# Sums of squares moved from VectorE to GpSimd, with the steps of a Mamba2 scan reordered

## The edit

The sum over the channel blocks is made by three GpSimd additions (1024, 512 and 256 columns folded to 128) in place of VectorE's reduction. The product with ones is issued by TensorE after the states, not ahead of the second half of Y; it and the second output product of a step take banks of the XP rotation. VectorE does the first half of Y between the two convolutions, the second right behind them, and adds D*x to YD first, then multiplies YO by the growth in place of ebc, then adds the two. ScalarE casts the second chunk's high parts ahead of the last SiLUs.

The diff without the declarations of semaphores, the bank lookups and the feed-forward part:

```diff
@@ -205,19 +205,22 @@
 
         f_lowh, f_lowl, f_up = sem("f_lowh"), sem("f_lowl"), sem("f_up")
         f_silu, f_g, f_hi, f_lo, f_down = sem("f_silu"), sem("f_g"), sem("f_hi"), sem("f_lo"), sem("f_down")
-        s_aux = sem("s_aux")
+        s_aux, s_half4, s_half2 = sem("s_aux"), sem("s_half4"), sem("s_half2")
         f_s2h, f_s2l, f_end = sem("f_s2h"), sem("f_s2l"), sem("f_end")
         n_tile = table((b, o) for b in range(BATCH) for o in range(OT))
 
         def xp_order():
             order = []
             for t in range(LAST + 1):
+                w = step_units(t)[2]
                 for c in range(NC):
+                    if (t, c) == (LAST, 2):
+                        order += [("T", 0, kt) for kt in range(KT)]
                     order += [s for s in step_slices(t, c) if s[0] != "out"]
-            order += [("T", 0, kt) for kt in range(KT)] + [("A", 0, 0)]
+                    if c >= 2 and w is not None:
+                        order += [("ssq", w, c - 2), ("out", w, O_AT[c][1])]
             for b in range(BATCH):
-                if b:
-                    order.append(("A", b, 0))
+                order.append(("A", b, 0))
                 for o in range(OT):
                     order += [("w1", b, o), ("w3", b, o)]
                     if b == 0 and o == T_MID1:
@@ -236,13 +239,10 @@
                     if v is not None:
                         order += [("gram", v), ("btr", v)] if c == 0 else []
                         order += [("xt", v, c, 0), ("xt", v, c, 1)]
-                    states = [("st", v, c, 0), ("st", v, c, 1)] if v is not None and c + 1 < NC else []
-                    if c < 2:
-                        order += states
-                    elif w is not None:
-                        order += [("out", w, O_AT[c][0]), ("ssq", w, c - 2)] + states + [("out", w, O_AT[c][1])]
-                    else:
-                        order += states
+                    if c >= 2 and w is not None:
+                        order.append(("out", w, O_AT[c][0]))
+                    if v is not None and c + 1 < NC:
+                        order += [("st", v, c, 0), ("st", v, c, 1)]
             return order
 
         M = m_order()
@@ -331,9 +335,9 @@
             def load_growth(u, c):
                 b, g = batch_of(u), group_of(u)
                 if c > 1:
-                    sp.wait_ge(s_ye, n_ye[u, c - 1, 1])
+                    sp.wait_ge(s_y, n_y[u, c - 1, 1])
                 elif u:
-                    sp.wait_ge(s_ye, n_ye[u - 1, NC - 1, 1])
+                    sp.wait_ge(s_y, n_y[u - 1, NC - 1, 1])
                 rows = ecs[b, c, g * GH:(g + 1) * GH, :].rearrange("(k j) l -> j k l", j=2)
                 for j in range(2):
                     sp.dma_start(ebc[j * HD:(j + 1) * HD, :, :], rows[j].unsqueeze(0).to_broadcast([HD, CT, CHUNK])).then_inc(s_e, 16)
@@ -472,6 +478,18 @@
                 pool.wait_ge(s_yhi, n_yhi[w, c, h])
                 pool.tensor_tensor(yT_l[:, d, :, :], x_ch[:, w % 3, 4 * h:4 * h + 4, tok(c)], yT_h[:, d, :, :].bitcast(fp32),
                                    ALU.subtract).then_inc(s_ylo, 1)
+
+            def summed(w, c):
+
+                n = n_red[w, c]
+                pool.wait_ge(s_sq, n_sq[w, c, 1])
+                pool.tensor_tensor(sg[:, 0, :], sg[:, 0, :], sg[:, 1, :], ALU.add).then_inc(s_half4, 1)
+                pool.wait_ge(s_half4, n)
+                pool.tensor_tensor(sg[:, 0, 0:256], sg[:, 0, 0:256], sg[:, 0, 256:512], ALU.add).then_inc(s_half2, 1)
+                pool.wait_ge(s_half2, n)
+                if c >= 2 or w:
+                    pool.wait_ge(s_ssq, n_ssq[(w, 0) if c >= 2 else (w - 1, 1)])
+                pool.tensor_tensor(ssum[:, c % 2, :], sg[:, 0, 0:128], sg[:, 0, 128:256], ALU.add).then_inc(s_red, 1)
 
             def rstd(w, s):
                 pool.wait_ge(s_rs, n_rs[w, s])
@@ -512,12 +530,17 @@
                         advance(ahead_of(s))
                         if n == 0 and v is not None and c + 1 < NC:
                             decayed(v, c)
+                        if w is not None:
+                            summed(w, O_AT[c][n])
+                    if not ring and w is not None:
+                        summed(w, a)
+                        summed(w, z)
                     if not ring and v is not None and c + 1 < NC:
                         decayed(v, c)
                     if w is not None:
-                        rstd(w, c - 2)
                         y_low(w, z, 0)
                         y_low(w, z, 1)
+                        rstd(w, c - 2)
 
             pool.wait_ge(s_half, 1)
             for s in RING[:2]:
@@ -706,14 +729,13 @@
                     if follows is not None:
                         for q in range(4):
                             clamped(*follows, q)
+                if a is not None:
+                    y_high(w, z, 0)
+                    y_high(w, z, 1)
                 for k in waiting:
                     conv_silu(u, k)
-                if a is not None:
-                    y_high(w, z, 0)
                 if len(ring) <= 4 and follows is not None:
                     decays(*follows)
-                if a is not None:
-                    y_high(w, z, 1)
 
             def token_high(what, kt, src):
                 b = what[1]
@@ -869,20 +891,19 @@
             def y_half(u, c, h):
                 d = group_of(u) % 2
                 dve.wait_ge(s_ymm, n_ymm[u, c, h])
-                flat = YD[:].rearrange("p (k n) -> p k n", k=4)
+                grown = ebc[:, 4 * h:4 * h + 4, :]
+                if c:
+                    dve.wait_ge(s_y, n_y[u, c, h] - 1)
+                for n in range(4):
+                    k = 4 * h + n
+                    x = x_ch[:, u % 3, k, tok(c)]
+                    last = dve.scalar_tensor_tensor(ytmp[:, n, :] if c else x, x, cpar[:, d, PAR_D + k:PAR_D + k + 1], YD[:, tok(n)],
+                                                    op0=ALU.mult, op1=ALU.add)
                 if c:
                     dve.wait_ge(s_e, 32 * ((NC - 1) * u + c))
-                    dve.wait_ge(s_y, n_y[u, c, h] - 1)
-                    dve.tensor_tensor(ytmp[:], YO[:].rearrange("p (k n) -> p k n", k=4), ebc[:, 4 * h:4 * h + 4, :],
-                                      ALU.mult).then_inc(s_ye, 1)
+                    dve.tensor_tensor(grown, YO[:].rearrange("p (k n) -> p k n", k=4), grown, ALU.mult).then_inc(s_ye, 1)
                     dve.wait_ge(s_ye, n_ye[u, c, h])
-                    dve.tensor_tensor(ytmp[:], flat, ytmp[:], ALU.add).then_inc(s_yf, 1)
-                    dve.wait_ge(s_yf, n_yf[u, c, h])
-                    flat = ytmp[:]
-                for n in range(4):
-                    k = 4 * h + n
-                    dst = x_ch[:, u % 3, k, tok(c)]
-                    last = dve.scalar_tensor_tensor(dst, dst, cpar[:, d, PAR_D + k:PAR_D + k + 1], flat[:, n, :], op0=ALU.mult, op1=ALU.add)
+                    last = dve.tensor_tensor(x_ch[:, u % 3, 4 * h:4 * h + 4, tok(c)], ytmp[:], grown, ALU.add)
                 last.then_inc(s_y, 1)
 
             def state(u, c):
@@ -909,15 +930,9 @@
                 dst = x_ch[:, w % 3, k, :]
                 dve.tensor_tensor(dst, dst, sg[:, k % 2, :], ALU.mult).then_inc(s_yg, 1)
 
-            def reduced(w, c):
-                dve.wait_ge(s_sq, n_sq[w, c, 1])
-                if c >= 2 or w:
-                    dve.wait_ge(s_ssq, n_ssq[(w, 0) if c >= 2 else (w - 1, 1)])
-                dve.tensor_reduce(ssum[:, c % 2, :], sg[:].rearrange("p h (k n) -> p n (h k)", k=4), AX.X, ALU.add).then_inc(s_red, 1)
-
             def mean_square(w, s):
                 dve.wait_ge(s_ssq, n_ssq[w, s])
-                src = m_bank(("ssq", w, s))[:, 0:4].rearrange("p (c n) -> p c n", c=2)[:, :, 0]
+                src = xp_bank(("ssq", w, s))[:, 0:4].rearrange("p (c n) -> p c n", c=2)[:, :, 0]
                 dve.tensor_scalar(rst[:, 0, 2 * s:2 * s + 2], src, 1.0 / GC, EPS, ALU.mult, ALU.add).then_inc(s_rs, 1)
 
             def add_out(w, c):
@@ -969,20 +984,18 @@
                 else:
                     if len(ring) > 0:
                         taps(u, ring[0][2])
-                    if w is not None:
-                        reduced(w, O_AT[c][0])
+                    if v is not None:
+                        y_half(v, c, 0)
                     if len(ring) > 1:
                         taps(u, ring[1][2])
                     if v is not None:
-                        y_half(v, c, 0)
+                        y_half(v, c, 1)
                     if w is not None:
-                        reduced(w, O_AT[c][1])
                         mean_square(w, c - 2)
+                    if v is not None and c + 1 < NC:
+                        state(v, c)
+                    if w is not None:
                         add_out(w, O_AT[c][0])
-                    if v is not None:
-                        y_half(v, c, 1)
-                        if c + 1 < NC:
```

(39 more changed lines are left out.)

## The computation

```python
proj = hidden_states @ in_proj_w.T
gate, xBC, dt = jnp.split(proj, [INTER, INTER + CONV_DIM], axis=-1)
xBC = silu(causal_conv4(xBC))                     # x, Bm, Cm
# chunked scan over 4 chunks of 128 tokens
Ydiag = jnp.einsum('bchls,bcshp->bclhp', scores, xdt)
Yoff = jnp.einsum('bclhn,bchpn,bchl->bclhp', Cc, prev, jnp.exp(cs))
Y = (Ydiag + Yoff).reshape(Bsz, S, H, P) + x * D[None, None, :, None]
yg = y * jax.nn.silu(gate)
yg_g = yg.reshape(Bsz, S, NG, GROUP)
rstd = jax.lax.rsqrt(jnp.mean(jnp.square(yg_g), axis=-1, keepdims=True) + EPS)
out = (yg_g * rstd).reshape(Bsz, S, INTER) * norm_w
return out @ out_proj_w.T
```

## Where the time went without the edit

| what | value |
|---|---|
| median of 3 runs | 2153.5 us (2153.34 to 2154.23) |
| the profiled execution's own time | 2153.94 us |
| its span | 2152.1 us |
| TensorE busy | 1901.9 us (88%) |
| VectorE busy | 1453.8 us (68%) |
| ScalarE busy | 1308.6 us (61%) |
| GpSimd busy | 824.2 us (38%) |
| mean granted TensorE clock | 0.938 |

### Its profile

One profiled execution on the slowest core, in us unless ns is written; L12 is line 12 of the kernel. 1 busy time (PEld: TensorE's weight loads), 2 busy tenths in 40 slices (PEclk: granted clock), 3 DMA queues, 4 the chain that ended last, 5 costly groups with the idle time before them and its releaser, 6 DMA issues.

```text
span 2152.1 us, 27982 instructions
## 1 busy us (share of the span) xinstructions
PE 1901.9 (88%) x9936; PEld 1531.5 (71%) x9936; DVE 1453.8 (68%) x2124; ACT 1308.6 (61%) x2532; POOL 824.2 (38%) x632
## 2 busy tenths in 40 slices
PE   5588798989999898989898989898989888799897
PEld 4466677767777787777776777777767766677686
DVE  4477867786768677877778676868786877523212
ACT  4677657575757575767666666666766665323232
POOL 2122425243525252434433433444242523345353
PEclk9799999999999999999999999999999999999998
DMA  3325332342334232524152324332443242113342
GB/s 101 135 86 150 98 118 73 117 121 89 110 97 141 83 116 79 159 71 129 62 153 63 130 69 147 91 110 90 126 106 99 91 134 87 54 59 108 98 118 74
DMA packets 134249, 222.95 MB, mean 104 GB/s; under 512 B 11616, under 2 KB 65632, under 8 KB 125664
## 3 DMA queue, kind: packets, MB, share of 16 engines
q1 hardware_dynamic: 134112, 221.17, 34.1%
HBM read 215.88 MB, written 5.24 MB: 103 GB/s over the span
## 4 chain that ended last, share of the span: by engine, by line
PE 54%; DVE 22%; ACT 10%; issue 8%; DMA 4%; POOL 2%; SPq 0%; ACTq 0%; POOLq 0%; DVEq 0%
PE bank L1199 13%; PE bank L1201 12%; PE bank L1200 12%; PE bank L1259 5%; DVE ssum L916 4%; PE bank L1269 4%; DVE x_ch L822 3%; DMA raw<-w_stream 3%; PE bank L1253 3%; DVE x_ch L885 3%; DVE pm L867 3%; ACT pm L639 2%; PE bank L1236 2%; ACT sw_h L567 1%; DVE ytmp L876 1%
## 5 line engine op out<-in xcount | busy, mean ns | idle before, releaser
L437 POOL TENSOR_TENSOR sw_l<-raw,sw_h 128x512 fp32r<-128x512 f32 x334 | 463.3, 1394 | 871.8 <-ACT sw_h L567 871.6
L1199 PE MATMUL bank<-xT_h,sw_h 128*128 128x512 f32 x1336 | 550.9, 412 | 11.8 <-DVE x_ch L822 7.6
L1201 PE MATMUL bank<-xT_l,sw_h 128*128 128x512 f32 x1336 | 526.4, 394 | 0.0
L1200 PE MATMUL bank<-xT_h,sw_l 128*128 128x512 f32 x1336 | 526.3, 394 | 0.0
L822 DVE SCALAR_TENSOR_TENSOR x_ch<-bank,cpar,x_ch 128x511 f32<-128x511 f32 (+2 forms) x384 | 286.8, 747 | 66.0 <-ACT x_ch L615 57.0
L639 ACT ACTIVATE pm<-pm,gs 128x128 f32<-128x128 f32 x1024 | 321.3, 396 | 0.0
L1199 PEld LDWEIGHTS bank<-xT_h,sw_h 128*128 128x128 f32 x1336 | 255.5, 191 | 77.8 <-issue 17.2
L1200 PEld LDWEIGHTS bank<-xT_h,sw_l 128*128 128x128 f32 x1336 | 255.6, 191 | 56.6 <-issue 7.1
L1201 PEld LDWEIGHTS bank<-xT_l,sw_h 128*128 128x128 f32 x1336 | 254.4, 190 | 55.8
L615 ACT ACTIVATE x_ch<-bank,cpar 128x512 f32<-128x512 f32 x128 | 99.5, 777 | 268.7 <-PE bank L1201 267.8
L1199 PE MATMUL bank<-wo_h,yT_h 128*128 128x512 f32 x600 | 249.0, 415 | 7.7 <-POOL yT_l L473 7.7
(11 more groups left out here) (116 smaller groups left out, 2650.1 us busy)
## 6 DMA issues: line engine op xcount, KB each, us to landing
raw<-w_stream SPq DMA_DIRECT2D x352, 256.0 KB, 3.2
pm<-css SPq DMA_DIRECT2D x64, 1024.0 KB, 4.8
ebc<-ecs SPq DMA_DIRECT2D x96, 256.0 KB, 6.2
raw<-f_stream SPq DMA_DIRECT2D x92, 256.0 KB, 2.8
acc<-x_in SPq DMA_DIRECT2D x8, 256.0 KB, 4.3
gsd<-acc SPq DMA_DIRECT2D x2, 1024.0 KB, 4.4
gs<-gsd SPq DMA_DIRECT2D x16, 128.0 KB, 3.0
x_ch<-x_in SPq DMA_DIRECT2D x8, 256.0 KB, 5.2
```

The costliest lines, as they stand in the source:

```text
L437: pool.tensor_tensor(sw_l[:, d, :], src, sw_h[:, d, :].bitcast(fp32), ALU.subtract).then_inc(s_lo, 1)
L1199: pe.matmul(to, lh, rh, start=first, stop=False)
L1200: pe.matmul(to, ll, rh, start=False, stop=False)
L1201: return pe.matmul(to, lh, rl, start=False, stop=last)
```

## Timing with the edit

The kernel now needs 4.5% less time.

The changed kernel takes 2058.2 us (median of 4 runs, 2052.34 to 2062.51) against 2153.86 us for the kernel before, measured beside it: a ratio of 0.9546, with a 95% interval of 0.9512 to 0.9579. It is 4.5% faster. Its profiled execution took 2056.53 us, with a span of 2054.7 us.

What follows compares the result with a forecast made beforehand. TensorE was taken to set the scan's pace. The 106 us wait and some 65 us of clock made 171 us; with a good third returning as new waits, net about 105 us, thus 2048 us, range 1995 to 2120 us.

Steps and rivals of the forecast that it cites:

- TensorE sets the pace, and nothing is to be won in c = 0 and c = 1: In the scan's c = 0 and c = 1 steps TensorE is busy without a gap, 26.00 of 26 and 29.00 of 29 us.
- The whole wait of 106.2 us goes: TensorE's 31 waits for the product with ones, held by VectorE's reduction, 106.2 us in all, vanish entirely.
- VectorE's relief helps against the wait, beside GpSimd's sums and the late product: VectorE loses 64 reductions, 124 us in all; its c = 2 load falls from 21.7 to about 18 us, easing TensorE's wait.
- The clock shortfall after the wait comes back, 65 us in all: TensorE's granted clock, 0.88 in c = 2 and 0.93 in c = 3, recovers: about 4.4 us per unit over 15 units.
- A good third comes back as new waits at VectorE, for the scores above all: In c = 2 and 3, of 171 us a good third returns as new waits; diagonal products already wait for VectorE's scores.
- GpSimd's 64 sums take 157 us, and 20.4 us of work fit in a c = 2 step of 23 or 24 us: GpSimd pays 2.5 us per sum, 157 us in all; c = 2 then holds about 20.4 us of its work.
- The strongest way to a slower kernel: GpSimd's late low parts of yT hold TensorE some 5 us in each of 32 steps: 2200 us; chance of slower 0.11.

## Looking back

### Why the prediction was right, and which steps of it were wrong

The kernel before took 2153.9 us, the changed one 2058.2 us; 2048 us had been forecast. The way and the place of the gain were right. That the total came out only 10 us off was partly luck, since errors in its terms cancelled. The forecast had 106 us of waiting gone and 65 us of clock given back, less 66 us of new waits. Of the waiting 70 us went (106.2 to 36.5 us), TensorE's busy time for the same 9936 matmuls fell by 38 us (1901.9 to 1864.0 us), and 17 us came back as waits for the low parts of yT (7.7 to 25.1 us).

**The main cause.** TensorE stood before the product of the summed squares with ones, because the sum was not ready, and its granted clock fell after it. Two parts of the change act on this: the sums are made by GpSimd, and TensorE issues the product several us later, behind the second half of Y and the states. With the rest of the new order kept, the four combinations were measured (each ratio is to the kernel before as measured beside it, which has steps of 32.4 and 27.0 us):

| sums on | product | median, ratio | mean c = 2 | mean c = 3 |
|---|---|---|---|---|
| VectorE | early | 2125.7 us, 0.989 | 31.7 us | 26.7 us |
| VectorE | late | 1994.8 us, 0.930 | 25.7 us | 23.9 us |
| GpSimd | early | 2090.7 us, 0.974 | 32.4 us | 23.9 us |
| GpSimd | late (the change) | 2058.2 us, 0.955 | 29.8 us | 23.9 us |

In c = 3 either part alone takes the whole gain. In c = 2, the longer step, only the late place gains, and GpSimd's sums cost part of it. So the late place is the part that pays: it is worth 5.9% (131 us by the medians) with the sums on VectorE, and 2.0% (32 us) with the sums on GpSimd. All else in the new order, with the product early and the sums on VectorE, is worth 1.1%.

**The second half of the change works against the first.** Moving the sums from VectorE to GpSimd gained 1.0% in the old order (2124.9 us) and 1.5% in the new order with the product early, but with the product late it loses: 0.9546/0.930 = 1.026, 1994.8 us against 2058.2 us (63 us by the medians, 54 us between the profiled executions). Once the product is late, VectorE's sums cost TensorE 11.9 us of waiting, so that little is left for an emptier VectorE to win. With GpSimd's sums this wait is 36.5 us, and the wait for the low parts of yT, which come behind them in GpSimd's order, is 25.1 us in place of 11.0 us.

Step by step:

- *TensorE sets the pace, and nothing is to be won in c = 0 and c = 1.* Right: cut at the true step bounds the two steps took 24.3 and 28.2 us in the mean before, 24.3 and 28.3 us after. The window taken for c = 2 before began 3.8 us after the start of the step; c = 2 was 31.9 us long and not 28, so there was more to win there than the rows chosen showed.
- *The whole wait of 106.2 us goes.* Wrong in size. 36.5 us of it stayed, all in c = 2.
- *VectorE's relief helps against the wait, beside GpSimd's sums and the late product.* This step failed for the change as a whole. With the new order and all the sums left on VectorE the kernel takes 1994.8 us (ratio 0.930) and not 2058.2 us (0.955); VectorE's relief helps only while the product is early.
- *The clock shortfall after the wait comes back, 65 us in all.* Right for c = 3: the granted clock went from 0.94 to 1.00 and the step from 27.0 to 23.9 us. Wrong for c = 2, where it is 0.90 before and 0.91 after in the mean. In one such step TensorE stands 2.53 us, issues the two products with ones, which have two columns each, stands 0.94 us more, and the next dozen matmuls start 0.43 us apart in place of 0.23 us. With the new order and the sums on VectorE both steps run at 1.00.
- *A good third comes back as new waits at VectorE, for the scores above all.* Wrong in place and in size: the wait for the scores went from 18.7 to 19.1 us. What came back came from GpSimd, and was 17 us of new waits and not 66. The Trainium skill says in "GPSIMD Engine Reference", section "Engine selection", that elementwise work on two inputs belongs on VectorE, with GpSimd about twice as slow. The traces agree: the same subtraction of 512 columns takes 692 ns on VectorE in the feed-forward part, and 1260 ns at the least on GpSimd.
- *GpSimd's 64 sums take 157 us, and 20.4 us of work fit in a c = 2 step of 23 or 24 us.* The sums took 178.6 us, and the step held 24.3 us of GpSimd work, in 30.2 us. This term was too small, in part because the window that began late showed 15.35 us of GpSimd work before the change where the whole step had 18.04 us. That the work fits by its sum was also the wrong test: part of it can begin only when ScalarE's casts are there, and the low parts of yT, on which TensorE waits, are its last item but one. The changed kernel's GpSimd worked from 978.8 to 1000.6 us of the trace with 0.43 us of idle time, while TensorE was ready at 994.3 us.

GpSimd's groups in the changed kernel show the three additions, 96.5 + 52.3 + 29.8 us, and the subtraction for the low parts of yT, whose mean rose from 1481 to 1615 ns:

```profile
L479 POOL TENSOR_TENSOR yT_l<-x_ch,yT_h 128x512 fp32r<-128x512 f32 x128 | 204.7, 1615 | 63.9 <-ACT yT_h L683 63.9
L486 POOL TENSOR_TENSOR sg<-sg 128x512 f32<-128x512 f32 x64 | 96.5, 1508 | 5.4 <-ACT sg L690 5.1
...
L488 POOL TENSOR_TENSOR sg<-sg 128x256 f32<-128x256 f32 x64 | 52.3, 817 | 5.0
L492 POOL TENSOR_TENSOR ssum<-sg 128x128 f32<-128x128 f32 x64 | 29.8, 466 | 5.0
```

*The strongest way to a slower kernel*, the low parts of yT coming late behind the sums in GpSimd's order, had been given some 5 us in each of 32 steps, and a total of 2200 us. It did act, but it lengthened the 16 c = 2 steps only, and there it was the smaller of two waits: in such a step TensorE stands 2.5 us for the sum (0.8 us with the sums on VectorE) and 1.1 us for yT, and a dozen matmuls start 0.2 us later each. In all c = 2 is 4.1 us longer than with the sums on VectorE (29.8 against 25.7 us). Over the 14 units measured that is 57 us, and the two profiled executions are 54 us apart.

Is it the amount of GpSimd's work or the place of the sum in its order? With the first sum moved ahead of the next low weight and xdec the kernel took 2049.7 us, as before within the intervals, so place alone does not mend it. With two of the three additions left out it took 2029.9 us, by the ratios only 1.0% less (0.9451 against 0.9546), since TensorE then waited 47.3 us for low parts of yT whose high parts ScalarE cast late. So the amount of GpSimd's work and the chain over ScalarE are nearly equal limits in c = 2; how much each costs stays open. Both changes at once were not tried.

### What to carry to other kernels

When an in-order engine waits for a small product, ask first whether the product can be issued later, behind work that is ready; here that was worth 5.9% with the sums left on VectorE, more than the whole change, and it turned the relief of the slow producer from a gain into a loss. Before moving work to an engine that is idle on average (GpSimd 38% busy), look at the stage where the work will land, and at what stands behind it in that engine's order: what counts is when the last item that someone waits for ends. Test the halves of a combined change alone, since one may be paying for the other, and what a half is worth depends on whether the other is there.

### What the runs showed of the hardware

GpSimd and VectorE slow each other here. In the changed kernel VectorE's addition of two SBUF tiles into x_ch (128x512) took 691 ns at the least, 928 in the median and 1905 at the most. The 23 of these 96 that ran beside no GpSimd instruction took 691 to 693 ns, the other 73 had a median of 945 ns. GpSimd's first addition of the sum took 1266 to 2249 ns; the 20 of 64 that ran beside no VectorE addition or multiply-add with two SBUF inputs took 1267 to 1299 ns. With the sums on VectorE in the same order the VectorE addition had a median of 693 ns, and VectorE's own reduction kept to 1930 to 2020 ns. The Trainium skill has this in "SBUF — State Buffer", section "Who interferes with whom": a VectorE instruction with two SBUF inputs contends with a GpSimd instruction that reads SBUF, and a tensor_reduce on trn2 never does. The durations agree. So the move gave VectorE back less than its reductions took: in the new order its busy time fell by 95 us (1433.0 to 1337.6 us) for 126 us of reductions, in the old order by 58 us (1453.8 to 1395.7 us) for 124 us.

In the run with two additions left out, TensorE issued the two products with ones (two columns each) and paused for 2.72 us; the next matmuls start 0.43 us apart, and 0.23 us apart again some 3 us later. With the new order and the sums on VectorE it paused 0.81 us ahead of the same products, and the granted clock of the step was 1.00. The Trainium skill, "TensorE: Matmul & The Clock Gate", section "What's actually happening", describes two levels, 1.2 and 2.4 GHz. By these figures 512 columns would take 0.43 and 0.21 us (an estimate); the slower spacing agrees, and the faster one nearly.
